# A fourth unit's scores made one stage earlier, in a macaron transformer layer on one core

### What is the reference?

```python
x = x + 0.5 * ffn(layernorm(x))        # 1024 tokens, hidden width 1376, rank-16 additions to each weight
x = x + attention(layernorm(x))
x = x + 0.5 * ffn(layernorm(x))

def attention(h):                      # 32 heads, QD = 128 + 64 rotary
    q = rmsnorm(h @ Wq_a) @ Wq_b       # rank 192
    ckv = h @ Wkv_a                    # rank 64, and 64 rotary columns shared by all heads
    kv = rmsnorm(ckv[..., :64]) @ Wkv_b
    scores = q_rotated @ k_rotated.T * QD ** -0.5
    probs = softmax(where(causal, scores, min))
    return (probs @ v) @ Wo

def ffn(x):
    hidden = silu(x @ gate_w.T + lora) * (x @ up_w.T + lora)
    return hidden @ down_w.T + lora
```

### Which lines change?

The three score pieces of unit 3 leave the attention list. They are made in step 10 of the second chunk, and the scores of units 1 and 2 and the queries of pair 2 move up within steps 8 to 10 to make room. The maxima and exponentials of unit 3 go with them. The transposes of unit 0 then wait for the last maximum of unit 3, which shares their bank. normalize is split into four parts that can be placed one by one, and the three lists are put in a new order up to unit 8. The operations and their number stay the same.

```diff
@@ -333,7 +333,7 @@
 
         def score_bank(u, n):
             m = 3 * u + n
-            return bank[2 + m % 2] if m < 3 * (EARLY - 1) else bank[n]
+            return bank[2 + m % 2] if m < 3 * EARLY else bank[n]
 
         def lat_x_bank(t):
             return bank[2 if t < CT else (5, 0)[t % 2]]
...
@@ -877,12 +871,10 @@
                 elif m in (6, 7):
 
                     pe.wait_ge(s_rope, m + 1)
-                elif m < 3 * (EARLY - 1):
+                elif m < 3 * EARLY:
 
                     pe.wait_ge(s_mx, m - 1)
-                elif m == 3 * EARLY - 1:
-                    pe.wait_ge(s_mx, m - 2)
-                elif u >= EARLY:
+                elif u > EARLY:
                     pe.wait_ge(s_mx, m - 2)
                 if m == 3 * EARLY:
 
...
@@ -908,7 +900,7 @@
                     pe.wait_ge(s_norm, u + 1)
                 if m == 0:
 
-                    pe.wait_ge(s_mx, 3 * (EARLY - 1) - 1)
+                    pe.wait_ge(s_mx, 3 * EARLY)
                 if m == 1:
 
                     pe.wait_ge(s_y[0], CT * NC + 1)
...
@@ -986,9 +978,10 @@
                     if j == 8:
                         scores(0, 1)
                     if j == 9:
-                        scores(1, 1)
+                        scores(1, 2)
                     if j == 10:
-                        scores(2, 0)
+                        scores(2, 1)
+                        scores(2, 2)
                     gate_or_up(0, 1, j, 1)
                     if 1 <= j <= CT:
                         project(j - 1)
...
@@ -999,9 +992,9 @@
                     if j == 8:
                         scores(0, 2)
                     if j == 9:
-                        scores(1, 2)
+                        queries(2)
                     if j == 10:
-                        scores(2, 1)
+                        scores(3, 0)
                     if j >= 1:
                         down(0, 1, j - 1)
                     if 2 <= j <= CT:
...
@@ -1010,12 +1003,16 @@
                         queries(0)
                     if j == 6:
                         queries(1)
-                    if j in (7, 8):
-                        scores(j - 7, 0)
+                    if j == 7:
+                        scores(0, 0)
+                    if j == 8:
+                        scores(1, 0)
+                        scores(1, 1)
                     if j == 9:
-                        queries(2)
+                        scores(2, 0)
                     if j == 10:
-                        scores(2, 2)
+                        scores(3, 1)
+                        scores(3, 2)
 
             def attention():
                 work_of = {"absorb": absorb, "wvo": value_weights, "queries": queries, "values": values}
...
@@ -1024,17 +1021,14 @@
                 down_tile(0, 1, HT - 1, 1)
                 turn_probs(0, 0)
                 turn_probs(0, 1)
-                scores(3, 0)
-                turn_probs(0, 2)
                 down_tile(0, 1, HT - 1, 2)
                 down_tile(0, 1, HT - 1, 3)
+                turn_probs(0, 2)
                 turn_probs(1, 0)
-                scores(3, 1)
-                scores(3, 2)
                 turn_latent_x(4)
                 turn_probs(1, 1)
+                turn_probs(1, 2)
                 turn_latent_x(5)
-                turn_probs(1, 2)
                 project(4)
                 turn_latent_x(6)
                 project(5)
...
@@ -1046,47 +1040,47 @@
                 project(7)
                 scores(4, 0)
                 turn_probs(2, 0)
+                turn_probs(2, 1)
                 scores(4, 1)
-                turn_probs(2, 1)
+                turn_latents(6)
                 turn_probs(2, 2)
-                turn_latents(6)
+                turn_probs(3, 0)
+                turn_latents(7)
                 scores(4, 2)
                 scores(5, 0)
-                turn_latents(7)
-                turn_probs(3, 0)
+                turn_probs(3, 1)
                 scores(5, 1)
-                scores(5, 2)
-                turn_probs(3, 1)
-                turn_probs(3, 2)
                 query_tile(3, 0)
                 query_tile(3, 1)
+                turn_probs(3, 2)
+                scores(5, 2)
+                turn_probs(4, 0)
+                value_weights(0)
+                turn_probs(4, 1)
                 values(1)
-                value_weights(0)
-                turn_probs(4, 0)
-                turn_probs(4, 1)
                 query_tile(4, 0)
+                query_tile(4, 1)
                 turn_probs(4, 2)
-                turn_probs(5, 0)
-                query_tile(4, 1)
-                turn_probs(5, 1)
-                turn_probs(5, 2)
                 scores(6, 0)
                 scores(6, 1)
                 scores(6, 2)
+                turn_probs(5, 0)
                 scores(7, 0)
+                turn_probs(5, 1)
                 query_tile(5, 0)
+                turn_probs(5, 2)
+                scores(7, 1)
                 query_tile(5, 1)
-                scores(7, 1)
                 scores(7, 2)
                 values(2)
                 scores(8, 0)
+                turn_probs(6, 0)
                 scores(8, 1)
-                turn_probs(6, 0)
+                turn_probs(6, 1)
                 scores(8, 2)
-                turn_probs(6, 1)
                 absorb(3)
+                turn_probs(6, 2)
                 value_weights(1)
-                turn_probs(6, 2)
                 for u in STEPS:
                     for n in range(3):
                         if u < UNITS:
...
@@ -1323,14 +1315,16 @@
                     if j in (6, 7):
                         for h in range(2):
                             queries_hi(j - 6, h)
-                    if 8 <= j:
-                        exponentials(j - 8, 0)
-                        exponentials(j - 8, 1)
                     if j == 10:
                         for h in range(2):
                             queries_hi(2, h)
                     if 8 <= j:
-                        exponentials(j - 8, 2)
+                        for n in range(3):
+                            exponentials(j - 8, n)
+                    if j == 9:
+                        both_swapped(2)
+                for n in range(3):
+                    exponentials(3, n)
 
             def attention():
                 work_of = {"absorb": absorbed, "wvo": value_weights, "queries": both_swapped, "values": values_hi}
...
@@ -1690,15 +1681,20 @@
                                                          low[:, u % 4, q:q + 1])
                 ins.then_inc(s_mx, 1)
 
+            def normalize_part(u, q):
+                if q == 0:
+                    dve.wait_ge(s_exp, 4 * (u + 1))
+                    nc.vector.reciprocal(recip[:, u % 4], sums[:, u % 4]).then_inc(s_rcp, 1)
+                    dve.wait_ge(s_rcp, u + 1)
+                i, N = SCORE[q][2], (q + 1) * P
+                ins = nc.vector.tensor_scalar(PR[u % 4][:, i:i + N], PR[u % 4][:, i:i + N],
+                                              recip[:, u % 4, q:q + 1], None, ALU.mult)
+                if q == QT4 - 1:
+                    ins.then_inc(s_norm, 1)
+
             def normalize(u):
-                dve.wait_ge(s_exp, 4 * (u + 1))
-                nc.vector.reciprocal(recip[:, u % 4], sums[:, u % 4]).then_inc(s_rcp, 1)
-                dve.wait_ge(s_rcp, u + 1)
-                for q in range(4):
-                    i, N = SCORE[q][2], (q + 1) * P
-                    ins = nc.vector.tensor_scalar(PR[u % 4][:, i:i + N], PR[u % 4][:, i:i + N],
-                                                  recip[:, u % 4, q:q + 1], None, ALU.mult)
-                ins.then_inc(s_norm, 1)
+                for q in range(QT4):
+                    normalize_part(u, q)
 
             def values_lo(pb):
                 dve.wait_ge(s_othi, pb + 1)
...
@@ -1747,8 +1745,17 @@
                         absorbed(1)
                     if j == 7:
                         absorbed(2)
-                    if 8 <= j:
-                        row_max(j - 8, 2)
+                    if j == 8:
+                        row_max(0, 2)
+                        row_max(1, 0)
+                        row_max(1, 1)
+                    if j == 9:
+                        rotated(2)
+                        normalize(1)
+                        row_max(2, 0)
+                    if j == 10:
+                        for n in range(3):
+                            row_max(3, n)
 
             def attention():
                 work_of = {"absorb": absorbed, "wvo": value_weights, "queries": rotated, "values": values_lo}
...
@@ -1757,64 +1764,79 @@
                 residual_tile(0, 1, 1)
                 late_stats(4)
                 late_stats(5)
-                row_max(3, 0)
                 some_stats(1, 4, 2)
                 residual_tile(0, 1, 2)
                 residual_tile(0, 1, 3)
                 latent_norm(4)
+                late_stats(6)
```

(118 more changed lines are left out.)

### What does the profiler show before the change?

The page is one execution under the profiler, slowest core; times in us unless marked ns, Lnnn a source line. Parts: engine busy times, 40 slices in busy tenths (PEclk is TensorE's granted clock), DMA queues, the critical chain, the costliest instruction groups (busy, mean ns, idle before and its releaser), DMA issues.

```text
span 892.0 us, 13405 instructions
## 1 busy us (share of the span) xinstructions
PE 878.3 (98%) x4791; PEld 709.3 (80%) x4791; DVE 551.8 (62%) x1474; ACT 474.0 (53%) x1188; POOL 239.8 (27%) x286
## 2 busy tenths in 40 slices
PE   8999999999999999999999999999999999999998
PEld 7788888888876778787878777777877788888886
DVE  7877563444798777777777777777776721232222
ACT  5332223334699788888888878888876200010000
POOL 3002122231215534534354434433340130000000
PEclk9999999999999999999999999999999999999999
DMA  9974411100101111001110111010015910000001
GB/s 304 356 309 176 178 30 51 57 1 2 70 5 58 38 48 48 30 19 49 48 48 1 48 48 48 4 46 27 28 55 226 428 70 1 1 30 18 1 1 47
DMA packets 17362, 68.09 MB, mean 76 GB/s; under 512 B 2128, under 2 KB 3808, under 8 KB 14480
## 3 DMA queue, kind: packets, MB, share of 16 engines
q1 hardware_dynamic: 16880, 66.35, 20.2%
q10 hardware_dynamic: 416, 0.89, 0.3%
HBM read 47.84 MB, written 19.40 MB: 75 GB/s over the span
## 4 chain that ended last, share of the span: by engine, by line
PE 91%; DVE 4%; ACT 3%; issue 1%; DMA 1%; POOL 0%; SPq 0%; ACTq 0%; POOLq 0%
PE bank L666 27%; PE bank L679 13%; PE bank L899 13%; PE bank L971 9%; PE bank L944 7%; PE bank L923 7%; PE bank L854 2%; PE bank L834 2%; PE bank L855 2%; PE bank L857 2%; PE bank L856 2%; PE bank L858 2%; PE bank L823 1%; PE bank L733 1%; PE bank L633 1%; DVE PR L1699 1%
## 5 line engine op out<-in xcount | busy, mean ns | idle before, releaser
L666 PE MATMUL bank<-XT,W 128*128 128x512 f32 x1056 | 251.1, 391 | 0.7 <-ACT XT L1120 0.6
L666 PEld LDWEIGHTS bank<-XT,W 128*128 128x128 f32 x1056 | 196.6, 188 | 41.5 <-issue 0.8
L1276 ACT ACTIVATE PR<-PR,low 128x512 f32<-128x512 f32 (+3 forms) x256 | 142.6, 558 | 55.7 <-DVE low L1688 55.2
L554 POOL TENSOR_TENSOR QF<-QF,SB 64x512 f32<-64x512 f32 x64 | 82.1, 1282 | 237.6 <-DVE SB L1672 235.1
L1146 ACT ACTIVATE S<-bank 128x512 f32<-128x512 f32 x44 | 26.3, 598 | 194.0 <-PE bank L666 194.0
L1688 DVE CUSTOM_DVE_ANT_0 PR<-bank,mask 128x512 f32<-128x512 f32 (+3 forms) x256 | 116.2, 486 | 21.1 <-PE bank L899 18.4
L1513 DVE TENSOR_TENSOR H<-bank,S 128x512 f32<-128x512 f32 x44 | 30.4, 690 | 149.6 <-PE bank L666 149.6
L679 PE MATMUL bank<-W,HH 128*128 128x512 f32 x352 | 109.8, 393 | 1.1 <-issue 1.1
L923 PE MATMUL bank<-ident,PR 128*128 128x128 f32 x640 | 101.3, 275 | 4.3 <-DVE PR L1699 4.0
L1287 ACT COPY PT<-bank 128x512 f32<-128x512 f32 (+1 forms) x192 | 93.6, 512 | 21.4 <-PE bank L923 20.7
L971 PE MATMUL bank<-WVO,OT 128*128 128x512 f32 x384 | 102.2, 403 | 0.0
(11 more groups left out here) (146 smaller groups left out, 1233.2 us busy)
## 6 DMA issues: line engine op xcount, KB each, us to landing
w_scratch<-W SPq DMA_DIRECT2D x11, 1536.0 KB, 5.5
W<-w_scratch SPq DMA_DIRECT2D x11, 1536.0 KB, 10.0
PV<-in_pair_v SPq DMA_DIRECT2D x16, 576.0 KB, 3.8
WF<-in_ffn_w SPq DMA_DIRECT2D x10, 768.0 KB, 12.7
PQ<-in_pair_q SPq DMA_DIRECT2D x16, 448.0 KB, 4.5
xres<-in_x SPq DMA_DIRECT2D x4, 256.0 KB, 5.7
xres<-in_x SPq DMA_DIRECT2D x1, 1024.0 KB, 15.8
out<-xres SPq DMA_DIRECT2D x1, 1024.0 KB, 4.2
```

The costliest lines, as they stand in the source:

```text
L554: nc.gpsimd.tensor_tensor(QF[r, h, :], QF[r, h, :], SB2[r, :], ALU.add).then_inc(s_qadd, 1)
L666: mm = pe.matmul(b[:], W[slot(j, n)][:, 2 * i + w, k * P:(k + 1) * P], XT[:, x, k, :], start=((k, w, x) == order[0]), stop=((k, w, x) == o ...
L1276: nc.scalar.activation(PR[u % 4][:, i:i + N], PR[u % 4][:, i:i + N], ACT.Exp, bias=low[:, u % 4, q:q + 1], scale=-1.0, accum_out=sums[:, u ...
```

### What were the times without the change?

| what | value |
|---|---|
| median of 3 runs | 893.75 us (893.71 to 893.84) |
| the profiled execution, its own time | 893.69 us |
| its span | 892.0 us |
| TensorE matmuls busy | 878.3 us, 98% of the span |
| VectorE, ScalarE, GpSimd busy | 551.8, 474.0, 239.8 us |
| TensorE not busy from 240 to 300 us, in six stretches of 10 us | 0.45 + 0.10 + 0.30 + 0.69 + 1.34 + 2.08 = 4.96 us |
| TensorE busy in each stretch of 10 us from 190 to 240 and from 300 to 380 us | 10.00 us |
| mean of one normalizing operation (four a unit) | 418 ns |

### What was predicted before the run?

TensorE was taken as the bound, with at most some 6.6 us to be had; 893.75 - 4.5 (late wait, clock, smaller waits) + 1.7 (ahead of the projection) gave about 890.9 us, between 887.8 and 894.3.

### Did it help?

The kernel needs nearly the same time, 0.26% more.

The changed kernel took 896.26 us (median of 10 runs, 895.63 to 897.04), the kernel before 893.75 us beside it: the ratio is 1.0026, with a 95% interval of 1.0017 to 1.0034. It is slower by 2.5 us, outside the range that was given and on the other side. The profiled execution took 895.95 us, its span is 894.2 us, 2.2 us more than before.

The account below looks back on a forecast made before the run.

Parts of the forecast that it names:

- The step that failed: Late in the stretch: most of TensorE's 3.30 us wait for unit 7's normalizing operations and of the clock loss goes, 3 to 4 us.
- A reading of the prediction: During unit 7's four normalizing operations, 4.38 us together, GpSimd was said to be at work in about half of that time.
- The clock: Behind TensorE's last wait: a clock of 0.83 over ten microseconds, about 1.7 us of lost matmul time, mostly to be won back.
- The gap ahead of the projection: Before tile 4's projection: without unit 3's scores as filler, TensorE should stand about 1.7 us, where the wait was 0.45 us.
- The smaller waits: TensorE's waits other than the 3.30 us one: some 1 us of them goes.
- The room on VectorE and ScalarE: Both nearly full from 280 to 290 us; 2.2 us of exponentials and 1.9 us of maxima move to the chunk's last steps.
- The rival named in the prediction: Projection wait grows to 3 us or more, lowering the clock: 895.6 us; slower by over 0.2% was given 0.15.
- The late wait only moves: Part of the way to 895.6 us: the late TensorE wait is shifted and not removed.

### Why was the prediction wrong?

**Main cause.** TensorE cannot start the query products of block 6 before GpSimd has made the rotary weights of pair 3, and GpSimd makes them behind the rotation of block 5. The change removed the wait just ahead of this one and did not make GpSimd earlier, so TensorE arrived early and waited there. It was idle for 4.55 us between 290 and 300 us, against 2.08 us before, and then ran the ten query matmuls at the lower clock, in 4.24 instead of 2.39 us. With those weights made ahead of the rotation the changed kernel took 891.27 instead of 896.26 us. The same exchange in the kernel before changed nothing (893.70 us).

**The step that failed.** The prediction said that most of TensorE's wait of 3.30 us for the normalizing operations of unit 7, and most of the clock loss behind it, would go, 3 to 4 us. The first half came true: the four operations fell from 4.38 to 1.53 us and that wait vanished. But it took the end of one wait for the end of the stretch. It named no term for GpSimd's weights at all. Only 0.81 us lay between their end (295.02 us) and TensorE's use of them (295.83 us), so no more than that could be had there unless GpSimd's work ended earlier. Instead that work ended 1.12 us later, at 296.14 us. Of this, 0.79 us is its later start (288.39 against 287.60, with VectorE's last rotary product starting at 287.63 against 286.83), and 0.33 us is its length (7.75 against 7.42 us). Starts in two profiles agree to some tenths only, but the later start goes with the move: with the new order alone the rotation began at 287.82 us, with the move alone at 288.45 us. A reading of the prediction hid how tight GpSimd was: it had GpSimd at work in about half of the 4.38 us of the normalizing operations, from 5.08 us of ten in the window from 280 to 290 us. In those 4.38 us themselves GpSimd worked almost without a pause, from 287.60 us on.

**The clock.** The prediction wanted to win back some 1.7 us of slow matmuls behind the old wait. Those matmuls, ahead of the query products, did run at the full clock, but TensorE only came to the next wait sooner by it, and the query products behind that one then took 1.85 us more. That is the clock and not the wait: with the wait filled by transposes of no use the changed kernel took 894.22 us, 2.04 us less, and the granted clock stayed at 1.00. In the changed kernel it was 0.50 from 294 to 300 us, which is 1.2 GHz of 2.4. In the kernel before, the slow matmuls stood ahead of the query products, which themselves ran at the full clock from 296 us on. The Trainium skill, "TensorE: Matmul & The Clock Gate", Part 1, says that the gate lets through either half or all of the pulses according to how busy the engine has been; by that rule useless work saves the clock, and the trace agrees, with the clock at 1.00 through the filled wait and matmul starts 0.43 us apart in the one state and 0.23 in the other.

**The gap ahead of the projection.** The prediction had TensorE stand about 1.7 us there, because unit 3's scores no longer fill it. The mechanism was right: TensorE waited 1.19 + 0.49 = 1.68 us instead of 0.45, and the projection of tile 4 began at 244.25 instead of 243.42 us, 0.83 us later. Set against the old wait that is 1.23 us more idle time and not the 1.7 us that the sum charged.

**The smaller waits.** The sum had some 1 us of them go. From 250 to 290 us they fell from 1.21 us (with the front part of the 3.30 us wait left out) to 0.69 us, a gain of 0.52 us, and two new ones of 0.93 and 0.23 us came between 290 and 293 us, so as a whole nothing was won.

**The room on VectorE and ScalarE.** The prediction took their full stretch from 280 to 290 us as a sign that 2.2 us of exponentials and 1.9 us of maxima less would help. It helped less than it cost. With the move alone and the old order every later wait came 0.83 to 0.84 us later and at nearly its old length, and the kernel took 895.86 us. In the new order the room did shorten waits: with GpSimd's weights first in both, TensorE lacked 0.67 us from 250 to 290 us with the move and 1.19 us without it, but 1.69 us instead of 0.46 us from 240 to 250 us. With the order alone and GpSimd's weights first the kernel took 890.65 us, no more than with the move as well (891.27 us). Neither part alone is harmless, though: the order alone, with the weights left behind the rotation, took 895.97 us.

**The rival named in the prediction.** The way to 895.6 us was a wait at the projection of 3 us or more that takes the clock down there. The number came near, for another reason: that wait was 1.68 us and the clock stayed at 1.00 from 240 to 250 us. "The late wait only moves" was the true half of it.

**Still open.** Why the slow stretch lasts longer in some kernels behind a wait of the same length (3.29 and 3.30 us) isn't settled by these runs. It varies within one kernel too: 29 executions of the kernel before took 892.94 to 895.11 us, at a mean granted clock of 1.000 in the fastest and 0.996 in the slowest. Nor do the runs show why GpSimd's rotation and weights took 0.33 us longer in the changed kernel.

### What carries over to other kernels?

Before a wait is valued, list what else the work behind it needs and when each of those things is ready. The gain is bounded by the slack of the next one (the time between its being ready and its use), here 0.81 us and not 3.30 us. Look for it also on engines that look idle, as GpSimd was for 4.71 us just before it became the limit; its order had to change together with the three others. And a wait of some 3 us ahead of TensorE is priced with the clock behind it, here about 2 us more.

### What did the runs show of the hardware that was not expected?

- Idle TensorE time of 3.4 us, after two shorter waits of 0.93 and 0.23 us, was followed by over 4 us of matmuls at half clock. Filling 3.4 us with 32 transposes of 128 by 128 (3.66 us) avoided that fully and was worth 2.04 us.
- Kernels with a wait of 3.3 or 3.4 us also scatter more: the ten runs of the changed kernel cover 1.41 us, those of the order alone 1.78 us and 29 of the kernel before 2.17 us, against 0.60 us (eight runs) for the change with the weights first and 0.50 us (ten runs) with the wait filled.
- Four normalizing operations took 4.38 us while GpSimd was rotating queries. The same four took 1.53 us ahead of and between the rotary products, three of them while GpSimd was idle. In the kernel before, those of unit 8 took 1.28 us, with GpSimd idle since 295.02 us:

```profile
296.46 1.28 DVE L1699 TENSOR_SCALAR PR<-PR,recip 128x128 f32<-128x128 f32 x4
```

The Trainium skill, "SBUF — State Buffer", section "Who interferes with whom", says that a VectorE operation in a two-port mode and a GpSimd operation contend for a shared pair of ports: the one issued first holds it for its whole instruction and the other is blocked. The trace fits that in size, with 4.38 - 1.28 = 3.10 us lost beside GpSimd operations of about 1.4 us each (2.74 us for two); no run here separates it from other causes.
